# A drain in another order: row sums inverted one at a time, transposes and halves in other banks, the variance in one operation

**Trace summary.** The page is one execution under the profiler, slowest core; times in us unless marked ns, Lnnn a source line. Parts: engine busy times, 40 slices in busy tenths (PEclk is TensorE's granted clock), DMA queues, the critical chain, the costliest instruction groups (busy, mean ns, idle before and its releaser), DMA issues.

```text
span 593.5 us, 10772 instructions; the slowest of 8 cores (590.8 to 593.5 us)
## 1 busy us (share of the span) xinstructions
PE 413.5 (70%) x2337; PEld 322.3 (54%) x2337; DVE 543.9 (92%) x3664; ACT 305.9 (52%) x945; POOL 216.4 (36%) x702
## 2 busy tenths in 40 slices
PE   5888887777766655443268575463048999999996
PEld 4666665555444333221167475352036888888883
DVE  6999999999999999999898998999987899898986
ACT  4444444444444554454387483122014687788776
POOL 5444444444444444443424330000000145544442
PEclk9999999999999999999996576555558999999998
DMA  5910000000000000000000000000000001101112
GB/s 89 217 39 1 2 1 1 2 1 2 1 3 1 2 2 2 1 3 1 0 2 2 2 2 0 1 2 1 1 0 2 0 2 35 33 18 34 34 35 83
DMA packets 7238, 9.68 MB, mean 16 GB/s; under 512 B 2332, under 2 KB 3204, under 8 KB 7174
## 3 DMA queue, kind: packets, MB, share of 16 engines
q1 hardware_dynamic: 7174, 9.01, 6.7%
HBM read 5.07 MB, written 3.93 MB: 15 GB/s over the span
## 4 chain that ended last, share of the span: by engine, by line
DVE 47%; PE 34%; POOL 7%; ACT 7%; issue 5%; DMA 0%; POOLq 0%; DVEq 0%
DVE inv_pivots L585 8%; DVE Qt L589 6%; PE bank L1453 5%; PE bank L1497 4%; PE bank L1458 3%; DVE reflect_cols L511 3%; PE bank L1460 3%; PE bank L1459 3%; DVE refl L413 3%; POOL mcol L1140 3%; PE bank L1478 3%; DVE reflect_cols L413 2%; PE bank L1687 2%; ACT mrow_outer L1245 2%; POOL refl L1147 2%
## 5 line engine op out<-in xcount | busy, mean ns | idle before, releaser
L1257 ACT ACTIVATE refl<-refl,scale_back 118x1 f32<-118x1 f32 (+58 forms) x118 | 34.7, 294 | 97.4 <-DVE scale_back L507 97.4
L1140 POOL TENSOR_SCALAR mcol<-refl 118x1 f32<-118x1 f32 (+58 forms) x118 | 33.4, 283 | 84.1 <-DVE refl L517 81.2
L1478 PE MATMUL bank<-ident,mcol 118*118 118x118 f32 (+58 forms) x118 | 38.5, 326 | 36.4 <-POOL mcol L1140 34.6
L1497 PE MATMUL bank<-ident,refl 119*119 119x119 f32 (+58 forms) x118 | 38.9, 330 | 32.2 <-POOL refl L1147 32.1
L585 DVE RECIPROCAL inv_pivots<-Qt 120x14 f32<-120x14 f32 x354 | 60.8, 214 | 0.3
L1143 POOL TENSOR_TENSOR A<-A,urow_outer 118x118 f32<-118x118 f32 (+58 forms) x118 | 36.8, 312 | 50.0 <-ACT urow_outer L1241 50.0
L1453 PE MATMUL bank<-refl,reflect_cols 119*119 119x2 f32 (+58 forms) x236 | 42.8, 250 | 12.0 <-DVE reflect_cols L413 8.4
L1453 PEld LDWEIGHTS bank<-refl,reflect_cols 119*119 119x119 f32 (+58 forms) x236 | 32.6, 192 | 33.1 <-DVE reflect_cols L413 33.1
L589 DVE TENSOR_TENSOR Qt<-Dl,inv_pivots 120x14 f32<-120x14 f32 x354 | 49.1, 174 | 0.0
L1453 PE MATMUL bank<-refl 119*119 119x6 f32 (+58 forms) x236 | 41.8, 248 | 5.7 <-DVE refl L413 3.4
L1478 PEld LDWEIGHTS bank<-ident,mcol 118*118 118x118 f32 (+58 forms) x118 | 17.4, 147 | 46.4 <-POOL mcol L1140 45.8
(11 more groups left out here) (425 smaller groups left out, 1491.8 us busy)
## 6 DMA issues: line engine op xcount, KB each, us to landing
x_all<-in_x_dram SPq DMA_DIRECT2D x4, 960.0 KB, 17.0
out_dram<-o SPq DMA_DIRECT2D x15, 240.0 KB, 2.4
w_s<-in_L_gnn_W_dram SPq DMA_DIRECT2D x2, 256.0 KB
b_s<-in_L_gnn_b_dram SPq DMA_DIRECT2D x1, 240.0 KB
out_dram<-o SPq DMA_DIRECT2D x2, 120.0 KB, 2.0
wo_s<-in_L_gnn_wo_w_dram SPq DMA_DIRECT2D x1, 60.0 KB
gwb<-in_L_gnn_g_w_dram SPq DMA_DIRECT2D x1, 60.0 KB
phb<-in_L_gnn_ph_w_dram SPq DMA_DIRECT2D x1, 60.0 KB
```

The lines of the kernel that those rows point to most:

```text
L1140: pool.tensor_scalar(mcol[0:n, :], refl[0:n, GAP_COL, n - 1:n], -0.5, refl[0:n, D_COL, n - 1:n], ALU.mult, ALU.subtract).then_inc(nm_ready, 1)
L1478: te.transpose(bank[7][0:n, 0:n], mcol[0:n, :].broadcast_to([n, n]), ident[0:n, 0:n]).then_inc(mrow_done, 1)
L1497: te.transpose(bank[3][0:n, 0:n], refl[0:n, A_COLUMN, n - 2:n - 1].broadcast_to([n, n]), ident[0:n, 0:n]).then_inc(old_diagonal_done, 1)
```

**Timings so far.**

| | us |
|---|---|
| three runs, median (lowest to highest) | 595.63 (595.47 to 595.75) |
| profiled execution, its own time | 595.52 |
| its span on the slowest core | 593.5 |
| spans of the eight cores | 590.8 to 593.5 |
| 577.00 to 584.50 of the span: PE, DVE, ACT, POOL busy | 7.13, 6.17, 6.93, 1.72 |
| 584.50 to 591.10: PE, DVE, ACT, POOL busy | 4.05, 4.66, 4.19, 2.43 |
| 591.10 to 593.50: no engine busy, DMA share | 0.48 |

**Reference program.**

```python
h = relu(layernorm(x))                       # x: (128, 120, 512)
# first part; U: eigenvectors of the normalised Laplacian of adj (120 x 120)
h1  = relu((U^T h) @ W1 + b1)
x2  = h1 @ W2 + b2
g   = maxpool2(conv(x2, g_w) + g_b); phi = maxpool2(conv(x2, ph_w) + ph_b)
th  = conv(x2, th_w) + th_b
y   = softmax(th^T phi) @ g^T                # 512 x 256 scores for each batch
z   = batchnorm(conv(y^T, wo_w) + wo_b) + x2
x   = x + U z + z
# second part
h = relu(layernorm(x))
out = x + einsum('bnf,nm->bmf', h, adj*adj) + l1_bias
```

**Change tried.** In the drain VectorE inverts and scales each of the four row sums of the last batch as its exponential arrives, in place of one inversion of four after all of them. The transposes of that batch go to banks 0 and 1 in place of 4 and 5, and the halves of the last mixing to banks 2 and 4 in place of 1 and 2. ScalarE copies the transposed softmax ahead of one normalisation, and squares the last batch ahead of one rounded copy. VectorE takes the attention of the last batch ahead of one low part, each addition of a mixed result ahead of the next low part, and one addition behind both halves. GpSimd takes the mean of the last batch ahead of the variance before it. The variance is one operation in place of two, in every step and in the drain.

```diff
@@ -358,7 +358,7 @@
                 return bank[5 if self.n == 1 else 2]
 
             def transposed_bank(self, m):
-                return bank[(4 if self.last() else 6) + m]
+                return bank[(0 if self.last() else 6) + m]
 
             def plus(self, k):
                 return Batch(self.n + k)
@@ -945,8 +945,16 @@
                 dve.wait_ge(inv_ready, c.count())
                 for k in range(KC):
                     scaled = dve.tensor_scalar(p2[:, s, k, :], p2[:, s, k, :], rinv[:, s, k:k + 1], None, ALU.mult)
-                    if c.last() or k == KC - 1:
+                    if k == KC - 1:
                         scaled.then_inc(p_scaled, 1)
+
+            def invert_sums_apart(c):
+                s = c.n % 2
+                for k in range(KC):
+                    dve.wait_ge(exp_done, KC * c.n + k + 1)
+                    dve.reciprocal(rinv[:, s, k:k + 1], rsum[:, s, k:k + 1]).then_inc(inv_ready, 1)
+                    dve.wait_ge(inv_ready, c.n + k + 1)
+                    dve.tensor_scalar(p2[:, s, k, :], p2[:, s, k, :], rinv[:, s, k:k + 1], None, ALU.mult).then_inc(p_scaled, 1)
 
             def add_attention(d):
                 dve.wait_ge(r_done, d.count())
@@ -998,28 +1006,27 @@
                 last = Batch(B - 1)
                 keep_low_transpose(last.plus(-1), 0)
                 keep_low_transpose(last.plus(-1), 1)
-                invert_sums(last)
+                invert_sums_apart(last)
                 add_attention(last.plus(-1))
                 add_mixed(last.plus(-4))
                 keep_low_transpose(last, 0)
                 keep_low_transpose(last, 1)
+                add_attention(last)
                 keep_low_hp(last.plus(-3))
-                add_attention(last)
+                add_mixed(last.plus(-3))
                 keep_low_hp(last.plus(-2))
-                add_mixed(last.plus(-3))
                 add_mixed(last.plus(-2))
                 keep_low_hp(last.plus(-1))
                 for h, part in enumerate(HALVES):
                     dve.wait_ge(hpH_ready, last.n + h + 1)
                     dve.tensor_tensor(hpL[:, last.n % 2, part], hp[:, last.n % 2, part], hpH[:, last.n % 2, part],
                                       op=ALU.subtract).then_inc(late_hpL_ready, 1)
-                    if h == 0:
-                        add_mixed(last.plus(-1))
+                add_mixed(last.plus(-1))
                 for h, part in enumerate(HALVES):
                     dve.wait_ge(mix_done, last.n + h + 1)
                     if h == 0:
                         dve.wait_ge(out_saved[last.n % 2], last.plus(-2).turn(2))
-                    dve.tensor_tensor(o2[:, last.n % 2, part], bank[1 + h][0:N, part], xp[:, last.n % 4, part],
+                    dve.tensor_tensor(o2[:, last.n % 2, part], bank[2 + 2 * h][0:N, part], xp[:, last.n % 4, part],
                                       op=ALU.add).then_inc(out_added, 1)
 
             steps(vector_step)
@@ -1185,15 +1192,13 @@
             def variance(e):
                 s = e.n % 2
                 pool.wait_ge(ssq2_ready, e.count())
-                pool.tensor_tensor(out=ln2[:, s, 0:1], in0=sums[:, s, 1:2], in1=perD[0:N, 0:1], op=ALU.mult).then_inc(nm2_ready, 1)
-                pool.wait_ge(nm2_ready, e.count(4, -3))
-                pool.tensor_tensor(out=ln2[:, s, 4:5], in0=ln2[:, s, 0:1], in1=eps[0:N, :], op=ALU.add).then_inc(nm2_ready, 1)
+                pool.tensor_scalar(ln2[:, s, 4:5], sums[:, s, 1:2], 1.0 / D, EPS, ALU.mult, ALU.add).then_inc(nm2_ready, 1)
 
             def attention_factors(e):
                 s = e.n % 2
-                pool.wait_ge(nm2_ready, e.count(4, -2))
+                pool.wait_ge(nm2_ready, e.count(3, -2))
                 pool.tensor_tensor(out=ln2[:, s, 1:2], in0=ln2[:, s, 4:5], in1=exponents[0:N, 1:2], op=ALU.pow).then_inc(nm2_ready, 1)
-                pool.wait_ge(nm2_ready, e.count(4, -1))
+                pool.wait_ge(nm2_ready, e.count(3, -1))
                 pool.tensor_tensor(out=ln2[:, s, 2:3], in0=ln2[:, s, 3:4], in1=ln2[:, s, 1:2], op=ALU.mult).then_inc(nm2_ready, 1)
 
             def factors_step(a):
@@ -1218,8 +1223,9 @@
                 variance(last.plus(-2))
                 attention_factors(last.plus(-2))
                 attention_mean(last.plus(-1))
+                pool.wait_ge(nm2_ready, last.plus(-2).count(3))
+                attention_mean(last)
                 variance(last.plus(-1))
-                attention_mean(last)
                 attention_factors(last.plus(-1))
                 variance(last)
                 attention_factors(last)
@@ -1387,7 +1393,7 @@
 
             def normalised(f):
                 wait(act, mix_done, f.count(more=-2))
-                act.wait_ge(nm2_ready, f.count(4))
+                act.wait_ge(nm2_ready, f.count(3))
                 relu(f)
 
             def keep_hp(f, part=slice(0, D), half=0):
@@ -1429,17 +1435,17 @@
             def scalar_drain():
                 last = Batch(B - 1)
                 squares(last.plus(-2), x2)
+                keep_transposed(last)
                 normalised(last.plus(-3))
-                keep_transposed(last)
                 keep_hp(last.plus(-3))
                 normalised(last.plus(-2))
                 squares(last.plus(-1), x2)
+                squares(last, x2)
                 keep_hp(last.plus(-2))
-                squares(last, x2)
                 normalised(last.plus(-1))
                 keep_hp(last.plus(-1))
                 act.wait_ge(mix_done, last.n - 1)
-                act.wait_ge(nm2_ready, last.count(4))
+                act.wait_ge(nm2_ready, last.count(3))
                 for h, part in enumerate(HALVES):
                     relu(last, part)
                     keep_hp(last, part, h)
@@ -1706,6 +1712,7 @@
                 te.wait_ge(pTL_ready, last.count(2, -2))
                 mm3_late(bank[7][0:N, :], [w[:, :] for w in mixW2], (hpH[:, before.n % 2, :], hpL[:, before.n % 2, :]),
                          hpL_ready, before.count()).then_inc(mix_done, 1)
+                te.wait_ge(VgL_ready, last.count())
                 for k in range(KC):
                     te.wait_ge(p_scaled, last.n + k + 1)
                     for m in range(MC):
@@ -1720,7 +1727,7 @@
                 mix_late(last.plus(-1))
                 for h, part in enumerate(HALVES):
                     te.wait_ge(hpH_ready, last.n + h + 1)
-                    mm3_late(bank[1 + h][0:N, part], [w[:, :] for w in mixW2], (hpH[:, last.n % 2, part], hpL[:, last.n % 2, part]),
+                    mm3_late(bank[2 + 2 * h][0:N, part], [w[:, :] for w in mixW2], (hpH[:, last.n % 2, part], hpL[:, last.n % 2, part]),
                              late_hpL_ready, last.n - LATE + h + 1).then_inc(mix_done, 1)
 
             steps(tensor_step)
```

**Estimate beforehand.** The prediction took TensorE to bound the steady pipeline and placed the effect in the last 14 us. Little of the 0.4 us gain reaches the end, nearly cancelling a cost of about 0.35 us: 595.6 us, between 595.0 and 596.2.

**After the run.** The kernel needs nearly the same time, 0.15% more.

The changed kernel took 596.63 us, the kernel before 595.76 us in the same comparison (medians of 22 runs each). The ratio is 1.0015 with a 95% interval of 1.0008 to 1.0021: slower by 0.87 us, still within the 0.2% that the prediction held likeliest, but outside its range of 595.0 to 596.2 us. The profiled execution has a span of 594.9 us on its slowest core (593.5 before).

A forecast was written before the change was run, and what follows sets the result against it.

The forecast's parts named there:

- the 0.2% that the prediction held likeliest: Whole kernel: time within 0.2% of the kernel before, chance 0.85, against 0.08 for faster and 0.07 for slower.
- The transposes about 0.4 us earlier: Drain: inverting sums one at a time ends the fourth scaling near 580.0, not 580.39; copy, attention, last xp some 0.4 us earlier.
- The normalisation moved behind the transposes costs ScalarE 0.8 us and leaves the last normalisation 0 to 0.4 us earlier: ScalarE in the drain: 0.8 us of work moves onto its path; last normalisation 0 to 0.4 us earlier than 587.49.
- Gain and loss nearly cancel: End of the drain: the earlier transposes' small remaining gain nearly offsets about 0.35 us lost by the moved addition.
- strongest way to the other side: Drain: low parts waiting behind additions hold up mixing after mixing, crowded last stores add; 597.0 us, slower by over 0.2%, chance 0.07.
- The addition behind the halves costs 0.35 us of VectorE's time: VectorE at the end: 1.88 us from the second low part's start against 1.50, costing about 0.35 us.
- Nothing in the steady pipeline: Steady pipeline before the drain: bound by TensorE, with the shorter variance off that chain, so no effect expected.

**Why the prediction was wrong.**

**The outcome and its main cause.** The kernel became 0.87 us slower (ratio 1.0015, 1.0008 to 1.0021). The new orders of the drain cost more than the earlier transposes bring. From the first exponential of the last batch to the end of the span the kernel before took 16.47 us, with the separate inversions and banks alone 16.10, and with the whole change 17.36 (means of eight cores). So the change has a gain of 0.37 us and a loss of 1.26 us. The largest single part is the full addition moved behind both halves, since it holds a full store back until right ahead of the last two. Made alone in the kernel before, this move gave 596.44 us against 595.62. Taken back in the changed kernel it gave 596.03 us against 595.60, and returned 0.42 of the 17.36 us, nearly all in the stretch after the last addition (2.92 to 2.52 us). The other 0.84 us come with the rest of the reordering, through late rounded copies, late mixings and late factors of the layer norm. The parts overlap: TensorE's clock is worth 0.22 us of the changed kernel's drain, but hardly enters these 0.84 us, as it fell early on one core only with the addition taken back, and on two with the inversions and banks alone. The new order of GpSimd's means and its shorter variance are in those 0.84 us too and weren't run apart.

**The transposes about 0.4 us earlier: right.** The copy started 3.75 us after the first exponential and now starts after 3.32. With the inversions and banks alone the kernel took 595.18 us against 595.62 (ratio 0.9992, 0.9983 to 1.0002), and the time from the first exponential to the last addition was 13.59 us against 13.98, shorter on every core than on any before. The banks weren't run apart from the inversions. But the last scaling ends 2.78 us after the first exponential in place of 3.32, which covers the whole gain.

**The normalisation moved behind the transposes costs ScalarE 0.8 us and leaves the last normalisation 0 to 0.4 us earlier: missed on five of eight cores.** On the three cores whose clock held longer it starts 10.37 us after the first exponential in place of 10.42. On the other five it starts 0.04 to 0.18 us later, because it waits there for the mixing of the second batch before the last. With the inversions and banks alone, and every order as before, it starts at 10.00. ScalarE's order is not all of that difference. With it put back in the changed kernel the last normalisation still starts at 10.38, since ScalarE then waits 0.42 us on every core for factors from GpSimd, which takes the last mean ahead of the variance before it. The prediction had no term for this. ScalarE's move was not needed: with the normalisation still ahead of it, the copy of the transposes starts at the same 3.32 us.

**Gain and loss nearly cancel: this step failed, by two terms that were left out of the sum.** The prediction said that the full store would be issued some 0.7 us later, in front of the last ones, and gave that no price. The stretch after the last addition grew by 0.43 us on average, and on every core (2.86 to 2.97 us) it is longer than on any before (2.41 to 2.57). Where the move was the only one it grew by 0.56 us. The Trainium skill, DMA: Bandwidth & Descriptors, section Queues, rings and completion order, says that a transfer's completion count lands only after every earlier write of the same DMA engine. The traces fit it: with 0.49 MB in place of 0.39 MB started after the last addition, that stretch grew from 2.48 to 3.06 us. No run separates that rule from plain competition for the 16 engines.

The other term is the wait of TensorE. The prediction named late mixings only as its strongest way to the other side, at 597.0 us. The mixing of the second batch before the last ended at 8.55 us and now ends at 10.14 to 10.56 us. In the waits ahead of it the granted clock fell early on five of eight cores, to 0.64 to 0.72 of full speed in a stretch of 4.50 us where these cores had had 0.90 to 1.00. Those cores' drains, from the first exponential to the last addition, were 14.46 to 14.68 us, the other three's 14.16 to 14.25. With these waits filled with idle matmuls all eight were 14.16 to 14.31 us. The late mixing also delays its store, whose slot the last addition needs: five cores wait 0.18 to 0.28 us for it.

**Why the mixings are late.** ScalarE's rounded copies come later, since the last squares and the copy of the transposes go first, and VectorE's low parts stand behind additions. Neither order alone mends it. With ScalarE's order put back in the changed kernel the drain and what follows it are 17.11 us in place of 17.36, and most of that goes with the clock, which fell early on one core in place of five. The mixing still ends at 9.86 to 9.90 us on seven cores, as the addition ahead of the low part waits 0.58 us. With VectorE's put back they are 17.33 us, as VectorE then waits 1.73 us for a rounded copy. With the inversions and banks alone and every order of before they are 16.10 us.

**The addition behind the halves costs 0.35 us of VectorE's time: too large.** From the start of the second low half to the end I had 1.88 us against 1.50. With this move alone in the kernel before it measured 1.69 us (589.95 to 591.64), as VectorE starts an operation before the one ahead has ended (at 590.89, 0.60 us after one of 0.68 us), and the drain grew by 0.16 us on average.

**Nothing in the steady pipeline: right.** The last batch's exponentials started at 575.97 us in place of 576.08 (means of eight cores, which lie between 574.35 and 577.36), so nothing was lost there.

**What to carry to other kernels.**

Price the end of the span past the last instruction: a full store issued just ahead of the last ones cost 0.43 to 0.56 us here, though VectorE lost only 0.16 us by the same move. When an operation is moved forward on an engine that works in order, follow what it pushes back to its own consumer, and through the slots to the stores. This holds for GpSimd too: a mean moved forward there left ScalarE waiting 0.42 us for the factors of another batch, once ScalarE's own order was put back. Try a useful part (here the inversions, 16.47 to 16.10 us) without the reorderings that come with it.

**What the runs showed of the hardware.**

Two things were not expected. A power of 120 x 1 elements on GpSimd took 0.55 us, but 0.96 us when VectorE ran hpL<-hp,hpH beside it (586.26 to 586.95); the mean took 0.51 to 0.70 us under the same kind of operation and 0.19 us alone. Beside an addition that reads a bank the power stays at 0.55 us:

```profile
585.22 0.55 POOL L1200 TENSOR_TENSOR ln<-ln,exponents 120x1 f32<-120x1 f32 x1
...
585.40 0.69 DVE L968 TENSOR_TENSOR o<-bank,xp 120x512 f32<-120x512 f32 x1 [0.58 <-PE bank L1474]
```

The Trainium skill, GPSIMD Engine Reference, section Key points, says that GpSimd shares its SBUF interfaces with VectorE and contends with its operations that have two SBUF inputs. These rows agree.

The clock differed from core to core after the same waits. On core 5 of the changed kernel TensorE waited 0.93 us and, after one matmul, 0.92 us, and the next matmul took 0.78 us where its like had taken 0.49. On core 0 of the same run the same two waits left it at 0.49 us, and the clock fell only one wait later. The drains of the same kernel thus lie between 14.16 and 14.68 us from core to core.
